# Attention with plain logits 1.5 steps ahead of the transposed ones, one transpose of the maxima, the residual on ScalarE and GpSimd, and a reordered first step

**Profiler page.** The page is one execution under the profiler, slowest core; times in us unless marked ns, Lnnn a source line. Parts: engine busy times, 40 slices in busy tenths (PEclk is TensorE's granted clock), DMA queues, the critical chain, the costliest instruction groups (busy, mean ns, idle before and its releaser), DMA issues.

```text
span 460.7 us, 11325 instructions
## 1 busy us (share of the span) xinstructions
PE 434.7 (94%) x4376; PEld 357.3 (78%) x4376; DVE 301.2 (65%) x565; ACT 216.1 (47%) x375; POOL 208.9 (45%) x228
## 2 busy tenths in 40 slices
PE   2877999999999999999999999999999999999996
PEld 1755677677776666777888988889888898888986
DVE  7967689999998884367664645546445454454545
ACT  4564578877877884753523223232232322322321
POOL 6663778876877353596371060150240460550000
PEclk9997599999999999999999999999999999999999
DMA  9623021020120300030001010010010000000022
GB/s 222 217 69 141 4 71 46 29 73 31 44 72 22 101 25 2 2 137 2 1 1 68 1 63 6 1 68 1 0 68 0 0 0 0 1 1 0 1 91 93
DMA packets 18452, 20.48 MB, mean 44 GB/s; under 512 B 5096, under 2 KB 17128, under 8 KB 18408
## 3 DMA queue, kind: packets, MB, share of 16 engines
q1 hardware_dynamic: 15912, 19.45, 12.7%
q10 hardware_dynamic: 2496, 0.41, 0.5%
HBM read 11.30 MB, written 2.10 MB: 29 GB/s over the span
## 4 chain that ended last, share of the span: by engine, by line
PE 77%; DVE 15%; issue 5%; DMA 1%; ACT 1%; SPq 0%; POOL 0%; DVEq 0%; ACTq 0%; POOLq 0%
PE PS L1298 64%; DVE MX L1005 6%; PE PS L1426 4%; PE PS L1384 3%; DVE SM L997 2%; PE PS L1410 2%; DVE SM L1000 1%; DVE X L1029 1%; DVE ST L1036 1%; PE PS L1443 1%; PE PS L1325 1%; DMA QK<-Q 1%; DMA X<-in_x 1%; PE PS L1287 1%; DVE ST L907 1%
## 5 line engine op out<-in xcount | busy, mean ns | idle before, releaser
L1190 DVE TENSOR_TENSOR SM<-SM,PS 128x512 f32<-128x512 f32 x64 | 43.8, 687 | 106.0 <-PE PS L1298 62.5
L845 ACT ACTIVATE SM<-PS 128x512 f32<-128x512 f32 x64 | 38.1, 599 | 138.4 <-PE PS L1298 138.4
L1298 PE MATMUL PS<-H2H,WH 128*128 128x512 f32 x256 | 100.5, 393 | 0.0
L1298 PE MATMUL PS<-H2L,WH 128*128 128x512 f32 x256 | 100.0, 391 | 0.0
L1298 PE MATMUL PS<-H2H,WL 128*128 128x512 f32 x256 | 99.8, 390 | 0.0
L1005 DVE TENSOR_REDUCE MX<-PS 128x8 f16<-128x1024 f32 x64 | 77.7, 1214 | 15.0 <-PE PS L1384 14.9
L694 ACT ACTIVATE E<-PS 128x1024 f32<-128x1024 f32 x64 | 65.4, 1022 | 25.3 <-PE PS L1410 24.0
L1298 PE MATMUL PS<-WL,MH 128*128 128x256 f32 x256 | 71.6, 280 | 0.0
L1298 PE MATMUL PS<-WH,MH 128*128 128x256 f32 x256 | 71.6, 280 | 0.0
L1298 PE MATMUL PS<-WH,ML 128*128 128x256 f32 x256 | 71.4, 279 | 0.0
L453 POOL TENSOR_SCALAR WH<-WS 128x512 fp32r<-128x512 f32 x18 | 26.8, 1491 | 70.3 <-PE PS L1298 69.7
(11 more groups left out here) (170 smaller groups left out, 689.2 us busy)
## 6 DMA issues: line engine op xcount, KB each, us to landing
WS<-in_Wexp SPq DMA_DIRECT2D x8, 768.0 KB, 4.4
QK<-Q SPq DMA_DIRECT2D x24, 128.0 KB, 2.1
QK<-K SPq DMA_DIRECT2D x21, 128.0 KB, 2.1
out<-X SPq DMA_DIRECT2D x8, 256.0 KB, 2.2
X<-in_x SPq DMA_DIRECT2D x3, 512.0 KB, 6.1
CTX<-in_ctxT SPq DMA_DIRECT2D x1, 768.0 KB, 6.5
X<-in_x SPq DMA_DIRECT2D x2, 256.0 KB, 4.0
QK<-MT SPq DMA_DIRECT2D x32, 4.0 KB
```

Of the source, the lines that this page charges most:

```text
L845: nc.scalar.activation(SIL[:, c, :], PS[:, c, :], ACT.Silu).then_inc(silu_done, 1)
L1190: nc.vector.tensor_tensor(MID[:, c, :], SIL[:, c, :], PS[:, 2 + c, :], ALU.mult).then_inc(m_done, 1)
L1298: last = mm(dst, s, m, start=n == 0, stop=n == len(ops) - 1)
```

**Starting point.**

| | before |
|---|---|
| time, median of 3 runs (lowest to highest) | 463.13 us (460.33 to 463.58) |
| the profiled execution: time / span | 462.54 us / 460.7 us |
| busy share: PE / PEld / DVE / ACT / POOL | 94% / 78% / 65% / 47% / 45% |
| attention (steps and what leads to them) | about 0 to 184.5 us of the span |
| chain that ended last, by engine | PE 77%, DVE 15%, issue 5%, DMA 1%, ACT 1% |
| L1005, row maxima on DVE | 64 instructions, 77.7 us, 1214 ns each |

**Task.**

```
q = rope((LN(x) @ Wq).reshape(b, n, 32, 8), pos)
k, v = split(ctx @ Wkv);  k = rope(k, pos)
w = softmax(einsum('bqhd,bkhd->bhqk', q, k) / sqrt(8))
attn = einsum('bhqk,bkhd->bqhd', w, v)
x = x + tanh(g_xattn) * (attn @ Wout + bout)
h = LN(x)
weights = router(sigmoid(h @ Wr / temperature))         # [b, t, 8], zone weights or top 2
gate, up = h @ Wg[e], h @ Wu[e]                          # experts 0, 1 also get low-rank terms
x = x + tanh(g_ffn) * sum_e weights[e] * ((silu(gate) * up) @ Wd[e])
```

**Patch.** Plain logits run two blocks further ahead: `both_logits` puts the transposed block k of batch b and the plain block that lies six blocks later into one instruction stream, head by head. The two then use different row groups. The maxima of a batch are transposed once (32 rows), copied once and spread by one DMA. The residual's read of PSUM and its scaling move from VectorE to ScalarE (into a new tile YS), its addition to GpSimd. The start and the first step are reordered: part of the zeroing changes engine, the first key rotation moves from GpSimd to VectorE, the statistics of later batches are spread between the row maxima, 64 small matmuls on constants run before and after the first transpose, and the key spread of the first pair is issued from SyncE. ScalarE's reordered start is not shown.

```diff
...
-    PARTS = [slice(0, 2), slice(2, 4), slice(4, 6), slice(6, 16)]
+    PARTS = [slice(0, 2), slice(2, 4), slice(4, 8), slice(8, 16)]
     LOADS = [slice(0, 2), slice(2, 4), slice(4, 8), slice(8, 12), slice(12, 16)]
...
-            def spread_max(b, half):
-
-                sp.wait_ge(mT_sb, 2 * b + half + 1)
-                sp.dma_start(QT[ROWS * (2 * half + 1) - 1:ROWS * (2 * half + 2):ROWS, (b // 2) % 2, :, toks(b)],
-                             MT[:, half, :]).then_inc(m_dma[half], 16)
+            def spread_max(b):
+
+                sp.wait_ge(mT_sb, b + 1)
+                sp.dma_start(QT[ROWS - 1:P:ROWS, (b // 2) % 2, :, toks(b)], MT[:]).then_inc(m_dma, 16)
...
             def step(i):
                 if live(i + 1):
-                    spread_max(i + 1, 0)
+                    spread_max(i + 1)
                 if spread_pair(i) is not None:
                     spread_q(spread_pair(i))
-                if live(i + 1):
-                    spread_max(i + 1, 1)
-                if spread_pair(i) is not None:
                     spread_k(spread_pair(i))
                 if i == B - 4:
                     load_low_rank()
 
+            spread_k(0)
             spread_q(0)
-            spread_max(0, 0)
             spread_k(1)
             spread_q(1)
-            spread_max(0, 1)
+            spread_max(0)
...
+            nc.gpsimd.memset(NEG[:], -1.0).then_inc(neg_ready, 1)
+            nc.gpsimd.memset(VA[:, :, :, HD:5 * HD], 0.0).then_inc(va_zeroed, 1)
+            nc.gpsimd.memset(VA[:, :, :, 6 * HD:8 * HD], 0.0).then_inc(va_zeroed, 1)
+            nc.gpsimd.memset(QT.rearrange("p m u n -> p (m u n)").bitcast(F32), 0.0).then_inc(qk_zeroed, 1)
+            pool.wait_ge(va_zeroed, 2)
+            nc.gpsimd.memset(VA[:, :, :, 16], 1.0)
+            nc.gpsimd.memset(VA[:, :, :, 49], 1.0).then_inc(va_ones, 1)
...
+            def residual(b):
+
+                pool.wait_ge(y_sb, b + 1)
+                pool.wait_ge(xb_done, b + 1)
+                nc.gpsimd.tensor_tensor(X[:, b, :], X[:, b, :], YS[:], ALU.add).then_inc(x1_done, 1)
...
-            rotate(pool, nc.gpsimd, 0, KW, KR, k_terms, k_turn, k_rot)
-            low16(pool, nc.gpsimd, 0, KR, K16, k_hi, k_lo, k_dma)
             c_low(2)
             rotate(pool, nc.gpsimd, 1, KW, KR, k_terms, k_turn, k_rot)
-            rstd1_of(2)
             rotate(pool, nc.gpsimd, 1, QW, QR, q_terms, q_turn, q_rot)
             low16(pool, nc.gpsimd, 1, KR, K16, k_hi, k_lo, k_dma)
+            rstd1_of(2)
             low16(pool, nc.gpsimd, 1, QR, Q16, q_hi, q_lo, q_dma)
...
             def step(i):
+                if live(i - 2):
+                    residual(i - 2)
                 if i == 1:
                     rotate(pool, nc.gpsimd, 2, QW, QR, q_terms, q_turn, q_rot)
...
                 if rp == 0:
+                    residual(B - 2)
...
+            def gated(b):
+                act.wait_ge(proj_ps, b + 1)
+                if b:
+                    act.wait_ge(x1_done, b)
+                nc.scalar.activation(YS[:], YBANK[:, 0:D], ACT.Copy, scale=TG2[:, 0:1]).then_inc(y_sb, 1)
...
             def first_step():
-                exps(0, 0)
-                m_evac(0, 1)
                 norm1(4)
                 norm1(5)
+                exps(0, 0)
                 exps(0, 1)
+                v_evac(1)
+                hT_high(2)
+                exps(0, 2)
+                m_evac(1)
                 act.wait_ge(d_pw[2], 16)
                 nc.scalar.activation(PWH[:, 2, :], PW[:, 2, :], ACT.Copy).then_inc(wo_hi, 1)
-                hT_high(2)
-                exps(0, 2)
-                m_evac(1, 0)
                 high16(2, KR, K16, k_rot, k_hi, k_dma)
                 exps(0, 3)
-                v_evac(1)
-                m_evac(1, 1)
                 norm1(6)
                 norm1(7)
                 split_third(0)
@@ -758,17 +764,17 @@
                 if live(b):
                     exps(b, 1)
                 if live(f):
-                    m_evac(f, 0)
+                    v_evac(f)
                 if q_pair(i) is not None:
                     hT_high(q_pair(i))
                 if h2_pair(i) is not None:
                     h2_high(h2_pair(i))
                 if live(b):
                     exps(b, 2)
+                if live(f):
+                    m_evac(f)
                 if live(t):
                     a_high(t)
-                if live(f):
-                    v_evac(f)
                 if i % 2 == 0 and q_pair(i - 1) is not None:
                     high16(q_pair(i - 1), QR, Q16, q_rot, q_hi, q_dma)
                 if i == 1:
@@ -777,49 +783,48 @@
                     high16(k_pair(i - 1), KR, K16, k_rot, k_hi, k_dma)
                 if live(b):
                     exps(b, 3)
-                if live(f):
-                    m_evac(f, 1)
                 if norm_batch(i) is not None:
                     norm1(norm_batch(i))
                 if i in SPLIT_STEPS:
                     split_third(SPLIT_STEPS.index(i))
+                if live(t):
+                    gated(t)
...
-            def clear_v():
-
-                nc.vector.memset(VA[:], 0.0).then_inc(va_zeroed, 1)
-                dve.wait_ge(va_zeroed, 1)
-                nc.vector.memset(VA[:, :, :, 16], 1.0)
-                nc.vector.memset(VA[:, :, :, 49], 1.0).then_inc(va_ones, 1)
+            def clear_k():
+
+                nc.vector.memset(KT.rearrange("p m u n -> p (m u n)").bitcast(F32), 0.0).then_inc(qk_zeroed, 1)
...
 
-            def residual(b):
-                dve.wait_ge(proj_ps, b + 1)
-                dve.wait_ge(xb_done, b + 1)
-                nc.vector.scalar_tensor_tensor(X[:, b, :], YBANK[:, 0:D], TG2[:, 0:1], X[:, b, :],
-                                               ALU.mult, ALU.add).then_inc(x1_done, 1)
-
             def stats2_of(b):
...
                 if live(f):
-                    row_max(f, 1)
+                    row_max(f, 2)
                 if live(r):
-                    residual(r)
                     stats2_of(r)
                     variance2(r)
                 if i == 1:
@@ -1081,7 +1077,9 @@
                     dve.wait_ge(inv_temp, 1)
                     nc.vector.tensor_scalar(HIT[:, 1:2], HIT[:, 0:1], 0.5, None, ALU.mult).then_inc(inv_temp, 1)
                 if live(f):
-                    row_max(f, 2)
+                    row_max(f, 3)
+                if i == 1:
+                    shift1(3)
                 if final:
                     logits_evac(0)
                 if live(t):
@@ -1092,8 +1090,8 @@
                     hT_low(q_pair(i))
                 if h2_pair(i) is not None:
                     h2_low(h2_pair(i))
-                if live(f):
-                    row_max(f, 3)
+                if live(f + 1):
+                    row_max(f + 1, 0)
                 if final:
                     logits_evac(1)
                 if live(t):
@@ -1101,7 +1099,7 @@
                 if final:
                     logits_place(1)
                 if live(f + 1):
-                    row_max(f + 1, 0)
+                    row_max(f + 1, 1)
                 if q_pair(i) is not None:
                     rope(q_pair(i), HBANK, q_ps, QR, QW, q_lo, q_terms)
...
-            clear_v()
+            clear_k()
             stats1_in(0)
             guess1_of(0)
             find_angles(True)
             shift1(0)
             find_angles(False)
             spread_trig()
+            hT_low(0)
+            q_weights(1)
             stats1_in(1)
             guess1_of(1)
-            hT_low(0)
-            q_weights(1)
+            rope(0, KBANK[0], k_ps, KR, KW, k_lo, k_terms)
             shift1(1)
-            stats1_in(2)
-            guess1_of(2)
-            rope(0, KBANK[0], k_ps, KR, KW, k_lo, k_terms)
+            rotate(dve, nc.vector, 0, KW, KR, k_terms, k_turn, k_rot)
             rope(0, HBANK, q_ps, QR, QW, q_lo, q_terms)
+            low16(dve, nc.vector, 0, KR, K16, k_hi, k_lo, k_dma)
             rotate(dve, nc.vector, 0, QW, QR, q_terms, q_turn, q_rot)
             hT_low(1)
             low16(dve, nc.vector, 0, QR, Q16, q_hi, q_lo, q_dma)
             rope(1, KBANK[1], k_ps, KR, KW, k_lo, k_terms)
             rope(1, HBANK, q_ps, QR, QW, q_lo, q_terms)
-            stats1_in(3)
+            stats1_in(2)
             row_max(0, 0)
+            stats1_of(6)
             row_max(0, 1)
+            stats1_of(7)
+            guess1_of(2)
             row_max(0, 2)
-            stats1_in(4)
+            stats1_of(8)
             row_max(0, 3)
             shift1(2)
+            stats1_of(9)
             row_max(1, 0)
             rope(2, KBANK[2], k_ps, KR, KW, k_lo, k_terms)
             row_max(1, 1)
-            stats1_in(5)
-            stats1_in(6)
-            stats1_in(7)
-            guess1_of(3)
+            stats1_of(10)
             row_max(1, 2)
             hT_low(2)
             row_max(1, 3)
-            shift1(3)
+            stats1_of(11)
+            stats1_of(12)
```

(209 more changed lines are left out.)

19 lines of the change are left out of this document (7 added, 12 removed).

**Estimate beforehand.** Where the change acts, VectorE and TensorE together were taken to bound the kernel. 463.1 less 5.5 (full steps), 1 (last steps) and 5.5 (first step), plus 0.3 (last residual), gave about 451.5 us, between 446 and 458.5.

**Outcome.** Change in run time: +0.94%.

| | before | changed |
|---|---|---|
| median (lowest to highest), 4 runs each | 462.23 us (460.33 to 463.58) | 466.78 us (464.3 to 468.25) |
| ratio to before, 95% interval | | 1.0094 (1.0062 to 1.0126) |
| profiled execution: time / span | 462.54 / 460.7 us | 464.3 / 462.5 us |
| mean granted clock, profiled execution | 0.981 | 0.977 |

A forecast was written before the change was run, and what follows sets the result against it.

The forecast's parts named there:

- the last residual: Start of the experts: the last residual, now going through two engines, may cost 0.3 us.
- the gap should go and the clock hold: First step: spread statistics and two more plain blocks first close TensorE's idle gap around 40 to 42 us; 5.5 us net.
- The worth of the full clock: First step, clock 0.51 from 42.19 to 58.45 us: stretch about 8 us shorter, exponentials some 3 us later.
- Steady steps: VectorE loses 0.48 us a step, TensorE about 1; VectorE then sets the step, 8.4 us instead of 8.97.
- the forecast's rate: Full steps: 8.4 us instead of 8.97 each, 5.5 us over ten steps.
- The last steps: Lighter last steps of the attention: about 1 us saved.
- the start cancelled as forecast: Start of the kernel: warmed matmuls and an extra rotation on VectorE roughly cancel.
- GpSimd as the way to slower: GpSimd's two more additions stall VectorE's statistics 1 us a step and first-step clock drops elsewhere: about 468 us; slower 5%.

The follow-up runs named there:

- three of these orders mended: Changed kernel, ScalarE copying pair 2's hidden states before batch 1's values, GpSimd's statistics-free work before its power, VectorE's fourth row maximum before pair 2's key rotation: 460.21 us.

**Why the prediction was wrong.**

The prediction said 451.5 us, because the first step would run at full clock and save 5.5 us net, ten full steps 5.5 and the last ones 1, against 0.3 for the last residual. Measured were 466.8 us, 0.9% slower. The main cause is the reordered first steps: engines that run in order wait for each other there, TensorE stands idle 2.0, 2.9, 1.9 and 2.0 us, and its clock falls twice, to 0.51 from 35 to 48 us and to 0.54 from 63 to 70 us. With three of these orders mended and nothing else, the kernel took 460.2 us, 6.6 us less than the changed one (5.0 by the ratios to before) and within the noise of before (ratio 0.9985, 0.9957 to 1.0013).

**The step that failed: "the gap should go and the clock hold".** I had read one gap of TensorE at 40 to 42 us, behind a run of statistics on VectorE, and took it that spreading the statistics would close it. Those statistics did go from there, but TensorE stood idle 2.9 us at nearly the same place (40.4 to 43.3 us), and other gaps opened. The eight last statistics now end at 52.2 us, and GpSimd had the power that needs them ahead of work that needed nothing of them (it idled 4.84 us); the rotation of the next queries, the exponential behind it and a transposed block came late by that. ScalarE copied a value block ahead of the hidden states that VectorE was waiting for (3.66 us). And a fused block waits for whatever either half needs: the first one started at 35.78 us, at the end of the sixth row maximum, with the key rotation ahead of that in VectorE's order (how much of its delay the fusion itself makes was not measured). I had counted the work of each engine in that stretch (VectorE 9.3 of 16.3 us before) but not walked the new orders through. The Trainium skill says under "TensorE: Matmul & The Clock Gate", section "Architectural detail: the array is 16× 32×32, not 1× 128×128", that "ACT/DVE are strict FIFO"; the trace agrees: ScalarE stood idle 0.93 us ahead of its copy at 40.45 us, and the copy that VectorE waited for came only behind it. In place of 5.5 us gained, 3.2 us were lost by the start of step 3 (72.48 against 69.27 us).

**The worth of the full clock was wrong as well.** The forecast counted the whole stretch at half clock as TensorE's and took about 8 us off it. With the three orders mended and dummy matmuls in TensorE's gaps, the clock stayed at 1.00 from 24 to 63 us, and step 3 still started at 67.56 us, 1.7 us earlier than before and not 5.5. With the mended orders alone, at a clock of 0.50 from 35 to 48 us, it started at 67.45 us. VectorE, GpSimd and the spreads hold that stretch up once TensorE does not.

**Steady steps: mechanism half right, size wrong.** TensorE lost work as forecast: from 52.89 to 47.30 us busy in six steps, 0.93 us a step where I had said about 1. The fused block of sixteen matmuls takes 0.33 us (82.05 to 82.38 us) where two blocks took 0.55. The Trainium skill states under "TensorEngine Tiling (Array Packing)", section "Tiling Modes", that different tiles run weight loads and matmuls in parallel; the trace agrees, by that 0.33 us. But that gain brought no measurable time here: with the residual put back on VectorE and the fused blocks kept, six steps took 54.0 us, and before the change 53.77. What counts in these runs is VectorE's own relief: 51.09 to 48.95 us in six steps, 0.36 us a step and not 0.48, and its idle time rose from 2.7 to 3.4 us. The steps became 8.73 us (52.37/6) and not 8.4; nine of them, from step 3 to step 12, gave 1.9 us where the forecast's rate would have given 5. A lead of two more blocks does not shorten the way from one row maximum to the next, because the plain logits still have a single buffer (read from kernel and trace, not tested): the maximum at 88.83 us starts 0.29 us after VectorE ran out of work, and before the change one at 85.88 us started after 0.25 us.

**Not the spreads.** TensorE waited 3.9 us for the key spread (the DMA that lays the rotated keys out) in the steady part, which looked like the missing gain. With two of three spreads left out these waits went, and the six steps took 52.05 instead of 52.37 us.

**The last steps** gave 1.2 us where about 1 was forecast, and the start cancelled as forecast: the first plain logits came at 24.37 us against 24.69. Without the 64 dummy matmuls there the kernel took 466.9 us, the same as with them.

**The last residual: 1.7 us, not 0.3.** The chain of waits at the start of the experts, in the changed kernel:

```profile
191.61 1.28 ACT L843
...
193.36 0.97 ACT QK L868 x2
194.33 0.38 ACT YS L727
...
194.74 0.73 POOL H L439
195.47 2.13 POOL CTX L586
...
197.67 0.75 POOL X L418
...
198.44 0.44 DVE ST L1033
...
199.00 0.68 DVE SM L1195
```

ScalarE scales the last projection (L727) behind a table load and two low-rank copies, GpSimd adds it (L418) behind a norm and a router step of 2.13 us, VectorE's statistics and then its product for the experts wait for it, and TensorE idles 1.4 us. The stretch from the last transposed block to the end grew from 279.6 to 281.3 us; with the residual on VectorE it was 279.7.

**GpSimd as the way to slower.** I named GpSimd's additions, together with a clock that drops elsewhere in the first step, as the strongest way to a loss, at about 468 us. The clock did drop there, but the additions were not it: with the residual back on VectorE the kernel took 466.9 us. So that the measured 466.8 us lies near that figure is luck. GpSimd did hold others up, by the order of its first step: ScalarE waited 3.64 us for it.

**The clock's share.** In every kernel the time roughly followed the mean clock from run to run: before, 460.3 to 461.6 us at 0.985 and 463.6 to 464.3 at 0.974; changed, 464.3 at 0.977 and 468.3 at 0.963. At the same mean clock (0.977 and 0.978) the changed kernel's 464.3 us stands against 462.7 to 463.5 before, about 1.2 us more; the rest of the 4.5 us between the medians, about 3 us, goes with the lower clock of its usual run (0.970 against 0.981). That split is read from runs and not from an experiment, and a run that is late for another reason may lower the clock too. Filling TensorE's gaps with dummy matmuls, the waits left as they were, gave 462.8 us. Once the orders were mended, holding the clock at 1.00 by dummies brought nothing clear of noise (460.3 against 460.2 us; by the ratios to before, 0.9972 against 0.9985, 0.6 us less).

What stays open: each of the three orders was not run alone. The traces put 1.0 us of the 5.0 ahead of the idle stretch in front of step 2 (that of 2.03 us before 62.48 us) and 4.0 us on that stretch and the full clock behind it, which points to GpSimd's order.

**What to carry to other kernels.**

A reordering of engines that run in order is priced by walking each new order through the stretch, item by item, and not by the busy sums or by the one gap that it closes: put what waits for late data last, and what others wait for first. Fusing two independent blocks joins their waits as well, and saves time only if that engine sets the pace; count only the relief of the engine that does. Where an operation moves to two other engines, look at its last occurrence too, where it meets other work.

**What the runs showed of the hardware.**

- A microsecond at 1.2 GHz instead of 2.4 cost less than half a microsecond of this kernel's time. Before, mean clocks of 0.985 and 0.974 are some 14 and 24 us at the lower level ((1 - mean) x 2 x span, as that level is half of the other), and the times differ by about 3 us: an estimate of 0.3 us for each. With the orders mended, 35 to 48 us at 1.00 instead of 0.50 changed the median by 0.1 us, the time of the dummies that held it included.
- The clock fell after idle stretches of 2.0 us and less inside a sparse stretch (at about 35 us in the changed kernel, TensorE busy 7.05 of 11 us from 24 to 35), and in the same execution did not fall after 1.87 us (53.46 us). It did not fall at all in the profiled execution where dummies brought that busy time to 9.79 of 11 us.
- Where it falls differs between executions in a stretch with the same program. With the residual back on VectorE, TensorE had waited 1.67 and 0.31 us for its first two plain blocks, against 1.45 and 0.31 in the changed kernel, and the clock was at 0.50 from 27 to 33 us; in the changed kernel it was at 1.00 until about 35 us.
- Sixteen matmuls of 32 and 31 rows by 128 columns, on four row groups in one stream, took 0.33 us; eight and eight on two groups each took 0.55.
